# Splitting the projections' operands into two 16-bit parts and summing the second weight parts in PSUM

### What does this kernel compute?

```python
h = relu(layernorm(x))                      # 2048 x 512
q = h @ Wq + bq; k = h @ Wk + bk; v = h @ Wv + bv      # 512 x 512 weights, 8 heads
attn = q k^T / sqrt(64) per graph of 64 nodes, heads apart
eb = edge_attr @ We + be                    # one bias per edge and head
attn[graph, src, dst] += eb                 # scatter-add
x = x + (softmax(attn) v) @ Wo + bo
...                                         # two more layers use edge counts,
# the last: x = x + relu(segment_sum(support[src of edge] * edge_weight, dst))
```

### What was edited?

The weight sums get two products per unit: one of 64 columns for counts and first parts, and one of 32 columns for the second parts, which adds onto the first parts' sum in PSUM. ScalarE copies that sum into `w_slab` itself, and VectorE's addition is gone.

The projections of the first slab (8 pieces, now all ahead of the first batch) stay in float32, with weights from `w_raw`. The 88 others use two 16-bit parts of h and of the weights: high by high, low by high and high by low, 12 products of 256 columns for a piece. ScalarE makes the high parts and VectorE the low ones, for two tiles of h per slab and for 12 blocks of 128 x 512 weights, which are loaded anew one by one. The weights are scaled by a power of two, from the sum of their squares (three ScalarE passes, one TensorE product, five steps of VectorE). Wk and Wv are loaded behind the first gather, and Wq a little later than before. The parts of h and of the weights take the bytes of the float32 values.

```diff
@@ -257,8 +258,8 @@
             act.wait_ge(s["bias_mm"], k - 1)
         act.copy(m.attr_t[:, k % 2, cols], m.turn_ps[:, k % 2, cols]).then_inc(s["turned"], 1)
         if k == TGROUPS // 2:
-            act.dma_start(keep.wq[:], weight_view(io["L0_gnn_Wq"])).then_inc(keep.in_wq, 16)
-            act.dma_start(keep.wk[:], weight_view(io["L0_gnn_Wk"])).then_inc(keep.first["in_wk"], 16)
+            act.wait_ge(s["hist"], HSTEPS)
+            act.dma_start(keep.build.w_raw[0], weight_view(io["L0_gnn_Wq"])).then_inc(s["in_wq"], 16)
...
-    m.h_t = place("h0_t", [P, KT, SCOLS], F32, AT_REST + 11264)
...
     m.w_parts = place("w_parts", [P, 2, P, 2, 2], F16, AT_REST + 18944)
-    m.w_first = place("w_first", [P, BATCH, CCOLS], F32, AT_REST + 20992)
+    m.w_spare = place("w_spare", [P, D], F32, AT_REST + 20992)
     m.w_new = place("w_new", [P, 2, 512], F32, AT_REST + 23552)
...
-V_START = 41
+SLAB_START = 3
+V_START = 42
 V_BATCHES = LAST - 1 - V_START
+SPLITS = {0: (0, 1, 2), 1: (3, 4, 5), 2: (6, 7)}
+SPLITS.update({V_START - 4 + k: (2 * KT + k,) for k in range(KT)})
+
+
+def part_place(m, j):
+
...
@@ -594,16 +618,17 @@
             number += 1
     pieces["turns"], pieces["early"], pieces["start"] = [("h", 0), ("h", 1)], [], []
     add("early", 0, (0, 1))
-    add("start", 0, (2, 3, 4, 5))
-    add(1, 0, (6, 7))
+    add("start", 0, (2, 3, 4, 5, 6, 7))
     pieces[1] += [("h", 2), ("h", 3)]
     for slab in range(1, SLABS):
-        for part in SLAB_BATCHES[(slab + 1) % 2]:
+        for part in SLAB_BATCHES[slab % 3 == 1]:
             add(n, slab, part)
             n += 1
...
     assert n < V_START
+    for k in range(KT):
+        assert not any(piece[0] == "q" for b in range(V_START - KT, V_START) for piece in pieces[b])
...
@@ -720,7 +747,50 @@
         dve.scalar_tensor_tensor(m.eb_parts[:, z, units, H:HP], biases, keep.scale[:, 0:1], m.eb_parts[:, z, units, 0:H],
                                  ALU.mult, ALU.subtract).then_inc(s["parts"], 1)
 
-    def hots(n):
+    def h_low(t):
+
+        bank, _ = uses["h", t]
+        cols = slice(t % 2 * P, (t % 2 + 1) * P)
+        dve.wait_ge(s["h_copied"], t + 1)
+        dve.tensor_tensor(m.h_t[:, 1, :, cols], m.work_ps[:, bank].rearrange("p (k n) -> p k n", k=KT), m.h_t[:, 0, :, cols],
+                          ALU.subtract).then_inc(s["h_low"], 1)
+
+    def first_low():
+
+        dve.wait_ge(keep.prep["h_first"], 1)
+        dve.tensor_tensor(m.h_t[:, 1], m.h_first, m.h_t[:, 0], ALU.subtract).then_inc(s["h_low"], 2)
+
+    def weight_powers():
+
+
+        nonlocal k
+        bank, _ = uses["total"]
+        dve.wait_ge(keep.prep["w_total"], 1)
+        dve.tensor_copy(keep.w_undo, m.work_ps[:, bank, 0:3]).then_inc(s["dve"], 1)
+        k += 1
+        dve.wait_ge(s["dve"], k)
+        dve.tensor_scalar(keep.w_half, keep.w_undo.bitcast(I32), 24, None, ALU.logical_shift_right).then_inc(s["dve"], 1)
+        k += 1
+        dve.wait_ge(s["dve"], k)
+        bits = keep.w_powers.bitcast(I32)
+        dve.tensor_scalar(bits[:, 0:3], keep.w_half, -1, 204, ALU.mult, ALU.add)
+        dve.tensor_scalar(bits[:, 3:6], keep.w_half, 50, None, ALU.add).then_inc(s["dve"], 1)
+        k += 1
+        dve.wait_ge(s["dve"], k)
+        dve.tensor_scalar(bits, bits, 23, None, ALU.logical_shift_left).then_inc(s["dve"], 1)
+        k += 1
+        dve.wait_ge(s["dve"], k)
+        dve.tensor_scalar(keep.w_undo[:, 0:1], keep.w_powers[:, 3:4], float(HD) ** -0.5 / H_SCALE, None, ALU.mult)
+        dve.tensor_scalar(keep.w_undo[:, 1:3], keep.w_powers[:, 4:6], 1.0 / H_SCALE, None, ALU.mult).then_inc(keep.prep["w_scaled"], 1)
+
+    def weight_low(j):
+        dve.wait_ge(s["w_high"], j + 1)
+        which = j // KT
+        dve.scalar_tensor_tensor(part_of(keep, j, 1), part_place(m, j), keep.w_powers[:, which:which + 1], part_of(keep, j, 0),
+                                 ALU.mult, ALU.subtract).then_inc(s["w_low"], 1)
+
+    def hots(n, turned=()):
+
...
         dve.tensor_tensor(m.hot_eb[:, z].rearrange("p g (t c) -> p g t c", t=NT), values, tiles, ALU.mult).then_inc(s["hots"], 1)
 
     def evacuate(n):
 
-        q = n // 4
...
             out = keep.bias[:].rearrange("p (h t) m -> p t h m", h=H)[:, :, :, n]
             dve.wait_ge(s["bias_done"], n + 1)
             dve.tensor_tensor(out, m.bias_ps[:, 0:NT * H].rearrange("p (t h) -> p t h", h=H), out, ALU.add).then_inc(s["biased"], 1)
-        dve.wait_ge(s["first_part"], n + 1)
         if n % NBATCH == 0:
...
-                              keep.deg[:].rearrange("q b (g c) -> q b g c", c=part), ALU.add)
+            op = dve.tensor_tensor(keep.deg[:].rearrange("q b (g c) -> q b g c", c=part), m.deg_ps.rearrange("q g (c b) -> q b g c", c=part),
...
+                op.then_inc(s["added"], 1)
         if not first_round:
+            dve.wait_ge(s["slab"], n + 1)
             for c in range(GROUPS):
                 to_count = keep.count[:, :, c, n].rearrange("p s (b h) -> p b h s", h=2)
                 sums = m.cw_ps[:, 4 * c:4 * c + 4, 0:CCOLS].rearrange("p b (h s) -> p b h s", h=2)
...
 
     def copy_late(c):
 
...
+    pieces = projections(first_round)
     prep_keys(0)
     residual(0)
     hots(0)
+    if first_round:
+        first_low()
     for n in range(LAST):
         t, i = divmod(n, NBATCH)
         if n + 1 < LAST:
-            hots(n + 1)
+            hots(n + 1, [piece[1] for piece in pieces[n] if piece[0] == "h"])
         if first_round and n == 0:
+            weight_powers()
             residual(0, 1)
         if t + 1 < GTILES:
             if i == 4:
...
         if not first_round and n >= 4:
             add_weights(n - 4)
         evacuate(n)
+        if first_round:
+            for j in SPLITS.get(n, ()):
+                weight_low(j)
     for c in range(LAST - 4, LAST):
         if not first_round:
             add_weights(c)
...
         act.wait_ge(s["batch"], n + 1)
-        if n:
-            act.wait_ge(s["slab"], n)
         if first_round:
+            if n == 0:
+                act.wait_ge(s["h_low"], 2)
             to_count = keep.count[:, :, :, n].rearrange("p s c (b h) -> p s c b h", h=2)
             act.copy(to_count, m.cw_ps[:, :, 0:CCOLS].rearrange("p (c b) (h s) -> p s c b h", c=GROUPS, h=2))
-        act.copy(m.w_first[:], m.cw_ps[:, :, CCOLS:2 * CCOLS]).then_inc(s["first_part"], 1)
+        q = n // 4
+        if n % 4 == 0 and q >= 2:
+            act.wait_ge(s["chunk"], 4 * (q - 1))
+        slab = m.w_slab[:, q % 2, n % 4].rearrange("p (b c) -> p b c", b=BATCH)
+        act.copy(slab, m.cw_ps[:, :, CCOLS:2 * CCOLS]).then_inc(s["slab"], 1)
 
     def relu(t):
...
             act.wait_ge(s["out_h"], 16 * (t // 2))
-        act.copy(m.h_t[:, :, t % 2 * P:(t % 2 + 1) * P], m.work_ps[:, bank].rearrange("p (k n) -> p k n", k=KT)).then_inc(s["h_copied"], 1)
+        out = m.h_first if t < 2 else m.h_t[:, 0]
+        act.copy(out[:, :, t % 2 * P:(t % 2 + 1) * P], m.work_ps[:, bank].rearrange("p (k n) -> p k n", k=KT)).then_inc(s["h_copied"], 1)
+
+    def square(which):
+
+        act.wait_ge(keep.prep[("in_wq", "in_wk", "in_wv")[which]], 16)
+        out = (m.unread, m.w_slab[:, 0], m.w_raw[2])[which]
+        op = act.activation(out, m.w_raw[which], ACT.Square, accum_out=keep.w_squares[:, which:which + 1])
+        op.then_inc(keep.prep["w_squared"], 1)
+
+    def weight_high(j):
+        if j == 0:
+            act.wait_ge(keep.prep["w_scaled"], 1)
+        act.wait_ge(s[part_landed(j)[0]], part_landed(j)[1])
+        if j == 2 * KT:
+            last = max(piece[1] for n in range(LAST) for piece in pieces[n] if piece[0] == "q")
+            act.wait_ge(s["proj"], last + 1)
+        which = j // KT
+        act.activation(part_of(keep, j, 0), part_place(m, j), ACT.Copy, scale=keep.w_powers[:, which:which + 1]).then_inc(s["w_high"], 1)
 
     def copy_projected(piece):
-        kind, w, _, c = piece
...
         bank, _ = uses[piece]
         out, result = m.stage[:, w % STAGES], m.work_ps[:, bank, 0:SCOLS]
+        whole = kind != "v" and at == 0
         act.wait_ge(s["proj"], w + 1)
         if w >= STAGES:
             act.wait_ge(s[f"out_p{w % STAGES}"], 16 * (w // STAGES))
         if kind == "q":
-            act.activation(out, result, ACT.Identity, bias=keep.bq_col[:, c:c + 1], scale=scale).then_inc(s["projected"], 1)
+            act.activation(out, result, ACT.Identity, bias=keep.bq_col[:, c:c + 1],
+                           scale=scale / H_SCALE if whole else keep.w_undo[:, 0:1]).then_inc(s["projected"], 1)
...
         elif kind == "k":
-            act.activation(out, result, ACT.Identity, bias=keep.bk_col[:, c:c + 1]).then_inc(s["projected"], 1)
+            act.activation(out, result, ACT.Identity, bias=keep.bk_col[:, c:c + 1],
+                           scale=1.0 / H_SCALE if whole else keep.w_undo[:, 1:2]).then_inc(s["projected"], 1)
         else:
...
+            act.activation(out, result, ACT.Copy, scale=keep.w_undo[:, 2:3]).then_inc(s["projected"], 1)
```

(126 more changed lines are left out.)

20 lines of the change are left out of this document (11 added, 9 removed).

### What did one profiled run look like?

One profiled execution on the slowest core, in us unless ns is written; L12 is line 12 of the kernel. 1 busy time (PEld: TensorE's weight loads), 2 busy tenths in 40 slices (PEclk: granted clock), 3 DMA queues, 4 the chain that ended last, 5 costly groups with the idle time before them and its releaser, 6 DMA issues.

```text
span 1427.6 us, 23874 instructions
## 1 busy us (share of the span) xinstructions
PE 1387.5 (97%) x9887; PEld 853.9 (60%) x9887; DVE 906.8 (64%) x1404; ACT 549.0 (38%) x952; POOL 98.0 (7%) x85
## 2 busy tenths in 40 slices
PE   7899999999996999999999999999999999999998
PEld 7798988889986665544444444444444445444443
DVE  6998998999997887666664766542344232532322
ACT  2555565645544447621133112412243223432322
POOL 3211011001001211000000100002200000000000
PEclk9999999999997999999999999999999999999999
DMA  9543333254336660200000200012202222653201
GB/s 331 178 148 102 122 125 128 89 184 143 108 113 232 195 215 38 84 31 0 0 1 1 59 0 1 0 30 82 82 15 60 59 75 67 213 207 103 89 1 59
DMA packets 70121, 134.63 MB, mean 94 GB/s; under 512 B 11732, under 2 KB 24148, under 8 KB 68598
## 3 DMA queue, kind: packets, MB, share of 16 engines
q1 hardware_dynamic: 66814, 120.84, 25.4%
q0 software_dynamic: 1280, 5.77, 1.6%
q10 hardware_dynamic: 1912, 6.43, 1.2%
HBM read 79.69 MB, written 53.32 MB: 93 GB/s over the span
## 4 chain that ended last, share of the span: by engine, by line
PE 86%; DVE 7%; ACT 3%; issue 2%; DMA 2%; POOL 0%; ACTq 0%; DVEq 0%; SPq 0%; POOLq 0%
PE banks L2033 31%; PE banks L1967 13%; PE banks L2097 11%; PE banks L1035 7%; PE banks L1008 5%; PE banks L1383 3%; PE banks L1001 3%; PE banks L1043 3%; DVE x_sb L753 1%; PE banks L974 1%; PE banks L1911 1%; PE banks L1353 1%; PE banks L1371 1%; PE banks L1342 1%; DVE x_sb L740 1%
## 5 line engine op out<-in xcount | busy, mean ns | idle before, releaser
L2033 PE MATMUL banks<-g,count 128*128 128x512 f16 x1024 | 227.6, 379 | 0.5 <-DVE tiles L2299 0.5
L2033 PE MATMUL banks<-count,g 128*128 128x512 f16 x1024 | 223.6, 379 | 0.0
L1967 PE MATMUL banks<-w_parts,h_parts 128*128 128x512 f16 x960 | 215.3, 379 | 1.4 <-DVE g L2248 1.1
L2033 PEld LDWEIGHTS banks<-count,g 128*128 128x128 f16 x1024 | 99.5, 98 | 118.1
L2033 PEld LDWEIGHTS banks<-g,count 128*128 128x128 f16 x1024 | 99.7, 98 | 113.6 <-DVE tiles L2299 1.0
L2097 PE MATMUL banks<-g,part 128*128 128x512 f16 x768 | 165.9, 379 | 0.0
L1967 PEld LDWEIGHTS banks<-w_parts,h_parts 128*128 128x128 f16 x960 | 91.2, 98 | 115.0 <-issue 11.9
L753 DVE TENSOR_TENSOR x_sb<-eb_parts,x_sb 128x4096 f16<-128x4096 f16 x64 | 146.1, 2283 | 0.0
L1035 PE MATMUL banks<-x_sb 128*128 128x128 f16 x2048 | 126.3, 220 | 4.7 <-DVE x_sb L753 4.7
L2097 PEld LDWEIGHTS banks<-g,part 128*128 128x128 f16 x768 | 75.1, 98 | 90.6
L1035 PEld LDWEIGHTS banks<-x_sb 128*128 128x128 f16 x2048 | 120.8, 99 | 13.9 <-DVE x_sb L753 6.3
(11 more groups left out here) (301 smaller groups left out, 1886.2 us busy)
## 6 DMA issues: line engine op xcount, KB each, us to landing
weight_dram<-w_new SPq DMA_DIRECT2D x62, 256.0 KB, 2.4
count<-weight_dram SPq DMA_DIRECT2D x29, 512.0 KB, 6.9
qk_dram<-stage SPq DMA_DIRECT2D x64, 128.0 KB, 2.0
tiles<-x_dram SPq DMA_DIRECT2D x32, 256.0 KB, 3.6
x_dram<-tiles SPq DMA_DIRECT2D x32, 256.0 KB, 2.8
count<-in_x SPq DMA_DIRECT2D x4, 1024.0 KB, 11.8
h<-in_x SPq DMA_DIRECT2D x16, 256.0 KB, 4.3
h_dram<-h_t SPq DMA_DIRECT2D x8, 512.0 KB, 4.1
```

The lines of the kernel that those rows point to most:

```text
L1967: mm = pe.matmul(out, m.h_parts[:, slot, zh, k], m.w_parts[:, zw, k], start=n == 0 and layer != 3, stop=n == len(passes) - 1)
L2033: mm = pe.matmul(m.agg_ps[:, b], lhs, rhs, start=i == 0 and z == 0, stop=i == NT - 1 and z == 1)
```

### How long did it take before?

| | before |
|---|---|
| median of 3 runs | 1429.33 us (1427.74 to 1430.51) |
| profiled execution, its own time | 1428.89 us |
| its span | 1427.6 us |
| PE busy in the span | 1387.5 us (97%) |
| DVE busy | 906.8 us (64%) |
| ACT busy | 549.0 us (38%) |
| POOL busy | 98.0 us (7%) |
| HBM read, written | 79.69 MB, 53.32 MB |

### What did the forecast say?

The prediction took TensorE and VectorE, both nearly full in the building stage, as the bound. Most of the smaller of two similar gains, 16 us, less 4 given back: 1429 - 16 + 4 = 1417 us, range 1403 to 1433.

### Faster or slower?

Change in run time: -0.38%.

| | before | changed |
|---|---|---|
| median | 1429.18 us (6 runs, 1427.74 to 1430.51) | 1423.83 us (6 runs, 1421.18 to 1426.35) |
| ratio to before, 95% interval | | 0.9962 [0.9948, 0.9977] |
| profiled execution, its own time | 1428.89 us | 1426.35 us |
| its span | 1427.6 us | 1425.1 us |

The change gained 5.4 us; the forecast was 12, and the measured time lies inside the range of 1403 to 1433. The profiled execution of the changed kernel is the slowest of its six, so its trace shows 2.5 us of the 5.4.

A forecast was written before the change was run, and what follows sets the result against it.

The forecast's parts named there:

- the sum: Whole kernel: 1429 us before, less 16 gained in the building stage, plus 4 for start and small waits, giving 1417.
- Only a cut on both engines shortens it: Building stage, 5.92 us a batch: TensorE and VectorE are both nearly full, so only cutting both shortens it.
- A piece saves 0.39 us, the narrow products cost 0.27 a batch, TensorE gains 17: TensorE, building stage: 88 pieces return 34 us, 16 more products a batch cost 17, net gain about 17 us.
- VectorE gains about 22: VectorE, building stage: dropping the addition saves about 40 us in 64 batches, making low parts costs 18.
- The start gives back about 3: Start: key and value weights load behind the gather, first batch waits for the matrices' squares and total; about 3 us lost.
- Small waits for the low part of h, 1 us: Small waits for the low part of h may take 1 us more.

The follow-up runs named there:

- the last run: Changed kernel with the value weights' blocks split one batch earlier and same-size loads replacing the splitting of query and key weights: 1406.54 us, ratio 0.9835.

### Why the mechanism held and the size did not

**The main cause.** The change gained 5.4 us (1429.2 to 1423.8) instead of the forecast 12. The two cuts did what they should, and two stretches where the new splitting work stands in front of TensorE gave most of it back. In the other batches of the building stage the changed kernel gained 0.42 to 0.45 us each, 25.5 us in all. It lost 11.5 us between the first gather and batch 3, 10.0 us in the one batch where the first piece of v waits for its weights, and 2 us more behind the stage. With the four blocks of value weights split one batch earlier, and nothing else changed, the kernel took 1414.2 us instead of 1423.8. That is 9.7 us, more than the 5.4 that the change gained. With the splitting of the query and key weights at the start left out as well, it took 1406.5.

That the time fell near the forecast is in part luck: the batches gave 25.5 us where the sum had 16, and some 20 were given back where it had 4.

**"Only a cut on both engines shortens it": right for one half, too strong for the other.** The PSUM sum alone took 1437.4 us and the 16-bit parts alone 1438.7, against 1429.3 before. Between 110 and 300 us VectorE was busy 157 of 190 us in the first, where TensorE held the batches, and 189.9 of 190 in the second. But the 16-bit parts alone did shorten the batches, by 9.0 us where both cuts together give 25.5; that kernel came out slower because it pays for the start (9.3 us behind at batch 3) and the wait before v (7.2) as well.

**"A piece saves 0.39 us, the narrow products cost 0.27 a batch, TensorE gains 17": right in kind, too careful.** A piece went from 1.73 to 1.31 us, which is 37 us for 88 of them; the narrow products take 27.5 ns each, 0.19 us a batch more, 12 us. The sum is 25. That TensorE's busy time fell by just 17 us is chance, since products at the lower clock are busy longer (24 of them 5.1 us instead of 2.6). The Trainium skill, page "TensorE: Matmul & The Clock Gate", section "Back-to-back issue gap", puts products of 1 to 64 columns at a floor of about 25 ns; the trace agrees, with 27.5 ns for 64 and 32 columns in turn.

**"VectorE gains about 22": nearly.** Its busy time fell by 19 us over the span. The 14 low parts of h take 9.0 us and the low part of a weight block 0.75 us; the forecast had 0.65 for each.

**"The start gives back about 3": wrong, and a step that failed.** From the first gather of edge records to the bias sums of batch 3 the changed kernel took 45.9 us and the kernel before 34.4, so the start cost 11.5. The forecast priced the loads and the squares of the matrices and put the splitting of the eight query and key blocks into the average of VectorE's work. But that work, about 6 us on VectorE and as much on ScalarE, falls into the first three batches. There a relu behind three high parts held TensorE for 3.8 us, a one-hot behind the low parts for 3.1, and after both its clock fell (granted 0.54 and 0.67 in the 5 us windows behind them). With the value weights' blocks one batch earlier the same stretch took 46.2 us. With the splitting of the query and key blocks left out there too, and loads of the same size in its place that wait for no low part, it took 39.0, and the time fell from 1414.2 to 1406.5 us. So the splitting and the queue's waits for it are 7.2 us of the start; the other 4.6 (39.0 against 34.4) are what the forecast had at 3.

**"Small waits for the low part of h, 1 us": it named the wrong wait, the other step that failed.** TensorE never waited for the low part of h; it waited 5.8 us for the last low part of the value weights, a chain of a load (6.6 us from issue to use, with 2 MB issued ahead of it), a high part and a low part that no term of the sum held. With the clock behind it this cost 9.7 us. The diff shows the chain: the last of the four blocks is loaded one batch ahead, split in batch 41, and used first thing in batch 42.

**The clock's part.** Here a wait cost more than its length. After the 5.8 us the granted clock was 0.51 (1.2 GHz) between 315 and 320 us, and 24 products took 5.1 us instead of 2.6. When 96 unread products filled the wait, the granted clock was 1.00 (2.4 GHz) in that window, the 24 took 2.6 us again and the kernel 1420.9 us: 2.9 us of the 9.7 were the clock. The Trainium skill, same page, section "Part 1: The HAM clock gate", lists idling as what leads to the cold state of 1.2 GHz; the trace agrees by the 0.51.

**What stays open.** Whether the wait before v comes from the queue or from the shared buffer wasn't tried. The trace gives both a part: the load was issued 0.03 us after the block before it had freed the buffer, and it took 6.6 us where the median of the four blocks' loads is 3.8, so by this estimate the traffic ahead is some 2.8 of the 5.8 us. What makes the 2 us behind the stage, and what the 4.6 us of the start are made of, wasn't tried either. That the gathers' slow issue belongs to GpSimd and not to the data is not shown.

### What carries over to other kernels?

Where two engines are both nearly full, price the change on each, and expect little from half of it: here the cut on VectorE alone made the batches longer, and the cut on TensorE alone gave 9.0 us of the 25.5. Then don't spread one-off work over the average: set each piece of it down at the batch where it runs, and ask who waits for it there, above all at the start and where a new operand is first read. Reckon a long wait of TensorE at more than its length, because of the clock behind it: here 2.9 us on top of 5.8. And measure a start from an event that the change leaves alone: here the first gather came anywhere from 42.3 to 46.6 us in most traces, and at 52.7 in one.

### What did the runs show of the hardware?

- Pairs of products of 64 and 32 columns with the same 128x128 weights loaded for each ran at 55 ns a pair, against 43 ns for one of 96 columns: splitting a narrow product costs 12 ns.
- The issue of one indirect gather on GpSimd has a median of 1.7 us over 14 of them, but took 16.9 us in the profiled execution of the last run, which was 7 us above that run's median. GpSimd's timeline of that run:

```profile
71.65 16.92 POOL L688 DMA_INDIRECT gathered<-rec_dram,idx  x1 [0.30 <-issue]
```

In the changed kernel's timeline the issue of the same gather took 2.8 us:

```profile
74.46 2.77 POOL L688 DMA_INDIRECT gathered<-rec_dram,idx  x1 [0.30 <-issue]
```

VectorE was busy 24.9 of the 25 us from 60 to 85 in the last run, and in the changed kernel it stood 2.3 us for ScalarE in that stretch; whether that is the reason was not tried.
